# Graph attention layer with an 8192 x 8192 adjacency matrix on one core: first loads in one queue, W times the attention vector on TensorE, paired copies, and checks between the low parts

## The chip, the core and the metric

The kernel runs on one NeuronCore of a Trainium2 chip. The metric is the device time of one execution in microseconds (us), lower is better. A time is the median of several runs. One further execution was recorded by the hardware profiler, and all rows shown below are of that one.

## What is computed

```
h = relu(layernorm(x))                      # x: 8192 x 256, float32
H = h @ W_fc + b_fc                         # W_fc: 256 x 256
s_src = H @ w_att[:256];  s_dst = H @ w_att[256:]
scores = s_src[:, None] + s_dst[None, :] + b_att
scores = where(adj > 0, scores, -1e9)       # adj: 8192 x 8192, int32
alpha = softmax(scores, axis=1)
out = x + alpha @ H
```

In a row of scores s_src and b_att are constants, so the softmax depends on s_dst alone: with e = exp(s_dst - max), a row of alpha @ H is the sum over its neighbours j of e_j H_j, divided by the sum of their e_j.

## The kernel before, in words

**Stage 1** runs over 16 groups of 4 tiles, a tile being 128 rows of x. SP loads a group (`g_ext`, 512 KB). VectorE takes statistics of each tile (`group_statistics`, L660 and L663), ScalarE the square root (`deviation`, L536), VectorE a reciprocal with a Newton correction of five small dependent steps (`newton_step`, L670 to L682). The rows are then centred and scaled into `y`, tiles 0 and 1 of a group by VectorE (`centre`, L708), tiles 2 and 3 by ScalarE (L541). TensorE turns the group by 8 transposes of 128 x 128 (`turn` L368, `turn_by_tile` L379) into `turn_acc`, ScalarE copies them through a ReLU to `y_t` (`turned_half`, L547, two copies of 512 columns, with row sums read out), TensorE multiplies by `w_ext` (`times_w`, L388, two float32 matmuls of 258 columns for each tile), and ScalarE copies the products back over x in `g_ext` (`stored_g`, L555, two tiles at once). `w_ext` is W with two more columns, W times each half of the attention vector `w_att`; these columns are made by `weights()` on VectorE (L716, four products with a sum). The two columns of the product are s_dst and s_src of each row.

Meanwhile POOL loads the adjacency (L261, int32 to bf16, four pieces of 512 KB for each row tile of 128 rows), and once the last x group is there VectorE makes masks (`make_mask`, L757) and transposes them in blocks (`transpose_mask`, L762) in the gaps that the tables `STATS_AHEAD` and `EARLY_STEPS` set. Three row tiles must be ready (`FIRST_ROWS`) when stage 2 begins.

**Between the stages** the largest and least s_dst are found over all partitions (L808 to L820), e = exp(s_dst - max) is made (L617), scaled to `es` (L823), and stored in two float16 parts `e_high` and `e_low` (L824, L826). Each row e_j H_j is stored as the sum of a high and a low float16 part: ScalarE makes `high` (L622), VectorE `low` (`low_part`, L830). Five small steps (L874 to L882) decide whether the fast form may be used (`direct`); in this run it is.

**Stage 2** is 64 row tiles; each is 64 matmuls with `high_e` (L446, 258 columns, the last two being the parts of e) and 64 with `low` (L443). The first three row tiles run together, a tile of H at a time, as the parts become ready; the remaining 61 run one after the other, with an epilogue on VectorE (L836 to L854).

Every engine works through its own list in order and waits on semaphores. In the opening, TensorE first runs 44 transposes of the identity (`idle_turns`, L395) and 12 more behind the first group's turns. Its order for the first groups is:

```
            for g, before in ((0, GT - 1), (1, GT // 2)):
                times_w(g, g, end=before)
                turn_by_tile(g + 1, 1 - g)
                times_w(g, g, first=before)
```

Of the kernel before, what the change touches and what calls it, by code (L numbers as in the profile page):

```python
# [38 lines left out]
HIGH = PITCH  # L39

GT = 4
# [21 lines left out]
STATS_AHEAD = {2: (3,), 3: (4,), 4: (5,), 5: (6, 7), 6: (8,), 7: (9, 10), 8: (11, 12), 9: (13,), 10: (14,), 11: (15,)}  # L63
EARLY_STEPS = {9: 3, 10: 1, 11: 2, 12: 3, 13: 3, 14: 3, 15: 5}
# [12 lines left out]
WARM_FIRST, WARM_SECOND = 44, 12  # L77
# [10 lines left out]
def build(nc, x, adj, w_fc, b_fc, w_att, b_att, scratch, out):  # L88
    with ExitStack() as ctx:
# [14 lines left out]
        y_sums = sb("y_sums", [P, KH, NG])  # L104
# [6 lines left out]
        wa_b = sb("wa_b", [P, 2 * D])  # L111
        b_all = sb("b_all", [P, D])
# [32 lines left out]
        low, high = slots[:, :, 0:D], slots[:, :, HIGH:HIGH + D]  # L145
        high_e = slots[:, :, HIGH:HIGH + D + 2]
        e_high, e_low = slots[:, 0:NT, HIGH + D], slots[:, 0:NT, HIGH + D + 1]
# [10 lines left out]
        w_prod, w_sq = w_work[:, 0:2], w_work[:, 2]  # L158
# [15 lines left out]
        max_all = side_acc[:, 0, D:D + 1]  # L174
        one = ones_n[0:2]
        spare = side_acc[:, 1, 0:P]
        least_turned, least_all = turn_acc[0:2, 0, 0:2 * P], turn_acc[:, 0, 2 * P:2 * P + 2]
# [12 lines left out]
        units = sem("units")  # L190
        w_ready = sem("w_ready")
# [36 lines left out]
        summed_high = sem("summed_high")  # L228
# [37 lines left out]

        def is_direct(eng):
# [7 lines left out]
        def _(sp):  # L275
            sp.dma_start(g_ext[:, 0:DC, 0:D], x_groups[0][:, 0:DC]).then_inc(x_first_in, 16)
            sp.wait_ge(x_in[0], 16)
            for g in range(1, NG):
                sp.dma_start(g_ext[:, GT * g:GT * (g + 1), 0:D], x_groups[g]).then_inc(x_in[g], 16)

# [77 lines left out]
        def _(pe):  # L358
# [3 lines left out]
            def turn(g, k):  # L362
                pe.wait_ge(y_dve, DC * (g + 1))
                pe.wait_ge(y_act, (GT - DC) * (g + 1))
                wait(pe, yt_ready, KH * g)
# [5 lines left out]
            def turn_by_tile(g, k):  # L371
                wait(pe, yt_ready, KH * g)
# [9 lines left out]

            def times_w(g, k, first=0, end=GT):
                pe.wait_ge(yt_ready, KH * (g + 1))
# [17 lines left out]
            for g, before in ((0, GT - 1), (1, GT // 2)):  # L402
                times_w(g, g, end=before)
                turn_by_tile(g + 1, 1 - g)
                times_w(g, g, first=before)

# [5 lines left out]
            with pe.Fori(1, NG // 2 - 1) as w:  # L412
# [23 lines left out]
            pe.wait_ge(least_step, 2)  # L436
            nc.tensor.matmul(least_all, one, least_diag[:], start=True, stop=True).then_inc(least_all_ready, 1)
# [4 lines left out]
            def low_product(bank, slot, t):  # L442
                return nc.tensor.matmul(low_acc[:, bank, 0:D], turned_tile(slot, t), low[:, t], start=(t == 0), stop=(t == NT - 1))  # L443

            def high_product(bank, slot, t):
                return nc.tensor.matmul(acc[:, bank, 0:D + 2], turned_tile(slot, t), high_e[:, t], start=(t == 0), stop=(t == NT - 1))  # L446

            pe.wait_ge(transposed, FIRST_ROWS * F)
            pe.wait_ge(es_ready, 3)
            for t in range(HIGH_FIRST):  # L450
                pe.wait_ge(hi_ready, t + 1)
                for row in range(FIRST_ROWS):
                    high_product(row, row, t)
            for t in range(HIGH_FIRST):
# [10 lines left out]
            def direct_products():  # L465

                for first, end in PIECES:
                    pe.wait_ge(lo_dve, end)
                    for row in range(FIRST_ROWS):
                        for t in range(first, end):  # L470
                            mm_high = high_product(row, row, t)
                            mm_low = low_product(row, row, t)
                        if end == NT:
                            mm_high.then_inc(summed_high, 1)
                            mm_low.then_inc(summed, 1)

                def row_tile(i, bank, slot):
# [3 lines left out]
                    for t in range(NT):  # L481
                        mm = high_product(bank, slot, t)
                    mm.then_inc(summed_high, 1)
                    for t in range(NT):
                        mm = low_product(bank, slot, t)
# [39 lines left out]
        def _(act):  # L525
            act.dma_start(g_ext[:, DC:GT, 0:D], x_groups[0][:, DC:GT]).then_inc(x_in[0], 16)
            act.dma_start(w_ext[:, :, 0:D], w_fc.rearrange("(k p) d -> p k d", p=P)).then_inc(weights_in, 16)
            act.dma_start(wa_b[:], w_att.partition_broadcast(P)).then_inc(weights_in, 16)
            act.dma_start(b_all[:], b_fc.partition_broadcast(P)).then_inc(biases_in, 16)
            act.dma_start(shift_terms[:, 0:1], b_att.partition_broadcast(P)).then_inc(biases_in, 16)  # L530
# [25 lines left out]

            deviation(0)
# [6 lines left out]
            stored_g(0, 0)  # L564
            for n in range(DC, GT):
                centre(1, 1, n)
            turned_half(1, 1, 0)
            deviation(2)
            turned_half(1, 1, 1)
            stored_g(0, 1)  # L570
            for n in range(DC, GT):
                centre(2, 0, n)
            deviation(3)
            turned_y(2, 0)
            stored_g(1, 0)
            deviation(4)
            for n in range(DC, GT):
                centre(3, 1, n)
            stored_g(1, 1)
# [387 lines left out]
```

## Time and profile before

| what | value |
|---|---|
| median of 3 runs | 989.07 us (988.83 to 989.67) |
| the profiled execution, its own time | 989.91 us |
| its span, first to last instruction | 988.2 us |
| TensorE busy | 981.1 us (99%) |
| VectorE busy | 760.7 us (77%) |
| ScalarE busy | 87.4 us (9%) |
| mean DMA rate | 162 GB/s |

The median lies 0.84 us below the profiled execution's own time, and 1.7 us of that time lie outside the span. In the rows PE is TensorE, PEld its weight load, DVE VectorE, ACT ScalarE, POOL GpSimd; SPq and ACTq are the queues of SP and ScalarE. L388 is line 388 of the kernel. A time at the start of a row is in us from the start of the span.

### The profile page before, as it was taken

The page shows a single profiled execution, that of the slowest core. Times are in us where ns is not written, and L with a number is a line of the kernel's source. Part 1 is how long each engine was busy: PE and PEld are TensorE (multiplying, and loading weights), DVE is VectorE, ACT ScalarE, POOL GpSimd, SP SyncE. Part 2 cuts the span into 40 slices and gives each one's busy share as a digit, 9 for nine tenths or more (in the row PEclk, how much of TensorE's full clock was granted, in tenths as well). Part 3 has the DMA queues.
Part 4 walks back from the last instruction along what each step waited for, and adds up shares of the span by engine and source line. Part 5 has one row for each costly group of instructions (what it writes and reads, how often), then busy time and mean ns, then how long its engine had stood idle before and what let it go on. Part 6 is the DMA issues. An engine that isn't in the chain of part 4 may idle for free.

```text
span 988.2 us, 22430 instructions
## 1 busy us (share of the span) xinstructions
PE 981.1 (99%) x8648; PEld 873.8 (88%) x8648; DVE 760.7 (77%) x1431; ACT 87.4 (9%) x216; POOL 139.5 (14%) x262
## 2 busy tenths in 40 slices
PE   8999999999999999999999999999999999999998
PEld 7887888888888888888888888888888888888887
DVE  7999999997778777877787778777877778777611
ACT  5888500000000000000000000000000000000000
POOL 0310012111110111111111111111101110100000
PEclk9999999999999999999999999999999999999999
DMA  9999499999888888898889888988898889860000
GB/s 306 200 213 218 81 220 221 220 215 206 161 163 181 169 162 163 175 176 161 161 171 182 161 162 167 185 159 162 163 187 162 162 163 182 169 124 15 21 11 12
DMA packets 64487, 160.35 MB, mean 162 GB/s; under 512 B 6608, under 2 KB 31568, under 8 KB 64464
## 3 DMA queue, kind: packets, MB, share of 16 engines
q0 software_dynamic: 36864, 134.23, 71.1%
q1 hardware_dynamic: 26624, 24.91, 8.4%
q10 hardware_dynamic: 976, 0.92, 0.3%
q8 instruction: 12, 0.20, 0.1%
q14 instruction: 11, 0.09, 0.0%
HBM read 285.87 MB, written 8.39 MB: 298 GB/s over the span
## 4 chain that ended last, share of the span: by engine, by line
PE 99%; ACT 1%; issue 0%; DVE 0%; POOL 0%; ACTq 0%; DVEq 0%; POOLq 0%
PE acc L446 46%; PE low_acc L443 45%; PE acc L388 5%; PE low_acc L368 1%; PE low_acc L395 1%; PE low_acc L379 0%; ACT y_t L547 0%; ACT late L541 0%; ACT g_mem L555 0%; DVE late L854 0%; DVE g_mem L826 0%; DVE max_row L814 0%; ACT std L536 0%; ACT e L617 0%; PE low_acc L430 0%
## 5 line engine op out<-in xcount | busy, mean ns | idle before, releaser
L446 PE MATMUL acc<-g_mem,turned 128*128 128x258 f16 x4096 | 480.4, 273 | 0.5 <-DVE g_mem L826 0.5
L443 PE MATMUL low_acc<-g_mem,turned 128*128 128x256 f16 x4096 | 477.1, 273 | 0.0
L446 PEld LDWEIGHTS acc<-g_mem,turned 128*128 128x128 fp8e4 x4096 | 400.7, 98 | 50.5 <-issue 0.5
L443 PEld LDWEIGHTS low_acc<-g_mem,turned 128*128 128x128 fp8e4 x4096 | 400.8, 98 | 46.5
L757 DVE TENSOR_SCALAR mask<-raw 128x2048 fp8e4<-128x2048 bf16 x256 | 294.2, 1211 | 0.0
L762 DVE STREAM_TRANSPOSE turned<-mask 128x512 int32<-128x512 int32 x256 | 245.6, 1016 | 0.0
L261 POOL DMA_DIRECT2D raw<-adj x256 | 138.8, 544 | 730.2 <-DVE mask L757 659.2
L854 DVE SCALAR_TENSOR_TENSOR late<-low_acc,rden,late 128x256 f32<-128x256 f32 x64 | 31.0, 484 | 184.4 <-PE low_acc L443 183.8
L388 PE MATMUL acc<-w_ext,y_t 128*128 128x258 f32 x256 | 58.8, 381 | 0.6 <-ACT y_t L547 0.6
L388 PEld LDWEIGHTS acc<-w_ext,y_t 128*128 128x128 f32 x256 | 47.2, 190 | 7.5 <-ACT y_t L547 1.0
L849 DVE SCALAR_TENSOR_TENSOR late<-acc,rden,late 128x256 f32<-128x256 f32 x64 | 31.0, 484 | 2.2
L847 DVE SCALAR_TENSOR_TENSOR late<-late,lonely 128x256 f32<-128x256 f32 x64 | 29.8, 466 | 0.0
L660 DVE BATCH_NORM_STATS2 stats<-g_mem 128x6 f32<-128x256 f32 x64 | 25.1, 401 | 3.4 <-DMA g_mem<-x 3.4
L836 DVE TENSOR_TENSOR late<-late,b_all 128x256 f32<-128x256 f32 x64 | 26.7, 417 | 0.0
L622 ACT ACTIVATE g_mem<-g_mem,es (+1 forms) x64 | 26.0, 495 | 2.1 <-DVE g_mem L830 1.7
L830 DVE SCALAR_TENSOR_TENSOR g_mem<-g_mem,es (+1 forms) x64 | 25.7, 478 | 0.0
L838 DVE COPY e_sums<-acc 128x2 f32<-128x2 f32 x64 | 9.7, 152 | 20.8 <-PE acc L446 20.8
L555 ACT ACTIVATE g_mem<-acc 128x516 f32 (+1 forms) x32 | 19.2, 601 | 13.9 <-PE acc L388 12.3
L547 ACT ACTIVATE y_t<-low_acc 128x512 f32<-128x512 f32 x32 | 18.7, 593 | 2.9 <-PE low_acc L379 2.1
L541 ACT ACTIVATE late<-g_mem,neg_mean,rstd 128x256 f32 (+1 forms) x32 | 18.7, 596 | 1.9 <-DVE neg_mean L682 1.7
L843 DVE TENSOR_SCALAR den<-den,inv_bound 128x1 f32<-128x1 f32 x64 | 13.7, 214 | 2.3
L368 PE MATMUL low_acc<-ident,late 128*128 128x128 f32 x104 | 13.5, 273 | 0.6 <-ACT late L541 0.6
(75 smaller groups left out, 136.0 us busy)
## 6 DMA issues: line engine op xcount, KB each, us to landing
raw<-adj POOLq DMA_DIRECT2D x256, 512.0 KB, 9.1
late<-x SPq DMA_DIRECT2D x64, 128.0 KB, 7.6
out<-late SPq DMA_DIRECT2D x64, 128.0 KB, 6.9
g_mem<-x SPq DMA_DIRECT2D x15, 512.0 KB, 8.7
g_mem<-x ACTq DMA_DIRECT2D x1, 256.0 KB, 4.0
g_mem<-x SPq DMA_DIRECT2D x1, 256.0 KB, 3.7
w_ext<-L_gnn_W_fc ACTq DMA_DIRECT2D x1, 256.0 KB, 4.2
wa_b<-L_gnn_w_att ACTq DMA_DIRECT2D x1, 256.0 KB, 4.3
```

What stands on the lines that cost most here:

```text
L261: nc.gpsimd.dma_start(raw[q * QP:(q + 1) * QP, F * slot:F * (slot + 1)], adj_quarters[i, q]).then_inc(raw_in[slot], 16)
L388: mm = nc.tensor.matmul(g_acc[:, n, 0:NE], y_t[:, k, h, n * P:(n + 1) * P], w_ext[:, h], start=(h == 0), stop=(h == KH - 1))
L443: return nc.tensor.matmul(low_acc[:, bank, 0:D], turned_tile(slot, t), low[:, t], start=(t == 0), stop=(t == NT - 1))
L446: return nc.tensor.matmul(acc[:, bank, 0:D + 2], turned_tile(slot, t), high_e[:, t], start=(t == 0), stop=(t == NT - 1))
L622: nc.scalar.activation(high[:, t], g_ext[:, t, 0:D], ACT.Copy, scale=es[:, bass.ds(t, 1)]).then_inc(hi_ready, 1)
L757: nc.vector.tensor_scalar(mask[:, f], raw[:, F * slot + f], 0.0, None, ALU.is_gt, saturate=False).then_inc(masked, 1)
L762: nc.vector.transpose(turned[:, slot, :, f], words[:, f]).then_inc(transposed, 1)
L830: nc.vector.scalar_tensor_tensor(low[:, t], g_ext[:, t, 0:D], es[:, bass.ds(t, 1)], high[:, t], ALU.mult, ALU.subtract).then_inc(lo_dve, 1)
L836: nc.vector.tensor_tensor(shifted, x_res[:, n], b_all[:], ALU.add).then_inc(epi_step, 1)
L847: nc.vector.scalar_tensor_tensor(base, g_mean, lonely[:, 0:1], shifted, ALU.mult, ALU.add).then_inc(epi_step, 1)
L849: nc.vector.scalar_tensor_tensor(base, acc[:, n, 0:D], rden[:, 0:1], base, ALU.mult, ALU.add).then_inc(epi_step, 1)
L854: nc.vector.scalar_tensor_tensor(y_out[:, n], low_acc[:, n, 0:D], rden[:, 0:1], base, ALU.mult, ALU.add).then_inc(out_ready, 1)
```

## The change

1. **Loads.** The second half of group 0 and W move from ScalarE's queue to SP's, behind the first half; SP no longer waits for group 0 before it asks for group 1. The attention vector and the biases, spread over all partitions, follow behind group 3 on SP. ScalarE issues only two loads of 1 KB of the attention vector as rows (`wa_rows`).
2. **W times attention vector.** `weights()` is gone from VectorE. TensorE transposes W (4 blocks) and the vector's rows, ScalarE copies both out of PSUM (`w_turned`), TensorE makes the two columns with 4 matmuls 2 columns wide, ScalarE copies these to `w_ext` (`w_ready`).
3. **Idle turns.** 16 in place of 44 and 12.
4. **Copies by pairs.** In groups 0 and 1 (`PAIRED`) TensorE turns a pair of tiles into one bank (`turn_pair`) and ScalarE copies it with two copies of 256 columns (`turned_pair`), so that four copies stand for two. `times_w` waits for the pair it needs.
5. **Order.** TensorE's order is written out to group 5, the norms of W (L410, and their squares, L562) come after group 4 in place of group 1, and `STATS_AHEAD`, `EARLY_STEPS` and the place of `shift()` are new.
6. **Between the stages.** `high` and `low` change places in memory and the e parts go with `low_e` (258 columns, run first), `high` having 256. The exponential and `es` are made for 8 tiles first, then for the other 56. `e_low` and the last three checks stand between the first low parts on VectorE. `least_all` goes to a bank of `g_acc`, with a wait for the last `g_ready`.

```
-            sp.wait_ge(x_in[0], 16)
+            sp.dma_start(g_ext[:, DC:GT, 0:D], x_groups[0][:, DC:GT]).then_inc(x_in[0], 16)
+            sp.dma_start(w_ext[:, :, 0:D], w_fc.rearrange("(k p) d -> p k d", p=P)).then_inc(weights_in, 16)
...
+                if g == 3:
+                    sp.dma_start(wa_b[:], w_att.partition_broadcast(P)).then_inc(biases_in, 16)
...
             idle_turns(spare, WARM_FIRST)
-            turn_by_tile(0, 0)
-            idle_turns(spare, WARM_SECOND)
+            pe.wait_ge(weights_in, 48)
+            for h in range(KH):
+                for k in range(KH):
+                    nc.tensor.transpose(w_turned_acc[:, h, k], w_ext[:, k, h * P:(h + 1) * P], ident[:])
+            nc.tensor.transpose(wa_turned_acc, wa_rows[:], ident[0:2 * KH, 0:2 * KH]).then_inc(w_turned_psum, 1)
+            pe.wait_ge(w_turned, 2)
+            for k in range(KH):
+                for h in range(KH):
+                    mm = nc.tensor.matmul(w_columns[:, k], w_t[:, h, k * P:(k + 1) * P], wa_cols[:, h::KH], start=(h == 0), stop=(h == KH - 1))
+            mm.then_inc(w_columns_psum, 1)
+            turn_pair(0, 0)
+            turn_pair(0, 1)
             pe.wait_ge(w_ready, 1)
...
             deviation(0)
+            act.wait_ge(w_turned_psum, 1)
+            nc.scalar.activation(wa_cols[:], wa_turned_acc, ACT.Copy).then_inc(w_turned, 1)
+            nc.scalar.activation(w_t.rearrange("p h c -> p (h c)"), acc[:, 0], ACT.Copy).then_inc(w_turned, 1)
             for n in range(DC, GT):
                 centre(0, 0, n)
-            turned_y(0, 0)
-            act.wait_ge(weights_in, 32)
-            nc.scalar.activation(w_sq, w_ext[:, :, 0:D], ACT.Square).then_inc(w_sq_ready, 1)
+            turned_pair(0, 0)
+            act.wait_ge(w_columns_psum, 1)
+            nc.scalar.activation(w_ext[:, :, D:NE], w_columns, ACT.Copy).then_inc(w_ready, 1)
             deviation(1)
...
+            def turned_pair(g, m):
+                act.wait_ge(yt_psum, KH * g + m + 1)
+                for h in range(KH):
+                    nc.scalar.activation(y_t[:, g, h, 2 * m * P:2 * (m + 1) * P], turn_acc[:, m, 2 * h * P:2 * (h + 1) * P], ACT.Relu,
+                                         accum_out=y_sums[:, h, g + NG * m:g + NG * m + 1]).then_inc(yt_ready, 1)
...
-            nc.scalar.activation(e[:], g_ext[:, :, D], ACT.Exp, bias=neg_m[:, 0:1]).then_inc(e_ready, 1)
+            nc.scalar.activation(e[:, 0:SHIFT], g_ext[:, 0:SHIFT, D], ACT.Exp, bias=neg_m[:, 0:1]).then_inc(e_ready, 1)
+            nc.scalar.activation(e[:, SHIFT:NT], g_ext[:, SHIFT:NT, D], ACT.Exp, bias=neg_m[:, 0:1]).then_inc(e_ready, 1)
```

TensorE at the start of the program, before; `late` is the centred group `y`, `turned` a piece of the later mask memory that holds W's squares.

```order
L395 MATMUL low_acc<-ident 128x128 x44
L379 MATMUL low_acc<-ident,late 128x128 x8
L395 MATMUL low_acc<-ident 128x128 x12
L388 MATMUL acc<-w_ext,y_t 128x258 x6
L379 MATMUL low_acc<-ident,late 128x128 x8
L388 MATMUL acc<-w_ext,y_t 128x258 x6
L379 MATMUL low_acc<-ident,late 128x128 x8
L388 MATMUL acc<-w_ext,y_t 128x258 x4
L410 MATMUL low_acc<-turned,ones_n 128x256 x2
```

TensorE at the same place in the changed kernel, up to the turn of group 5 (here `turned` holds W transposed).

```order
L425 MATMUL low_acc<-ident 128x128 x16
L431 MATMUL acc<-ident,w_ext 128x128 x4
L432 MATMUL acc<-ident,wa_rows 128x4
L436 MATMUL acc<-wa_cols,turned 128x2 x4
L407 MATMUL low_acc<-ident,late 128x128 x8
L418 MATMUL acc<-w_ext,y_t 128x258 x6
L407 MATMUL low_acc<-ident,late 128x128 x4
L418 MATMUL acc<-w_ext,y_t 128x258 x2
L407 MATMUL low_acc<-ident,late 128x128 x4
L418 MATMUL acc<-w_ext,y_t 128x258 x6
L395 MATMUL low_acc<-ident,late 128x128 x8
L418 MATMUL acc<-w_ext,y_t 128x258 x6
```

The products with W now stand before the first turns of x, and group 1 is turned in two halves with one tile's product between them.

ScalarE at the start of the changed kernel, from the first deviation on.

```order
L589 ACTIVATE std<-mean_var,eps 128x4
L618 ACTIVATE wa_cols<-acc 128x4
L619 ACTIVATE turned<-acc 128x512
L594 ACTIVATE late<-g_mem,neg_mean,rstd 128x256 x2
L613 ACTIVATE y_t,y_sums<-low_acc 128x256 x2
L624 ACTIVATE w_ext<-acc 128x2x2
L589 ACTIVATE std<-mean_var,eps 128x4
L613 ACTIVATE y_t,y_sums<-low_acc 128x256 x2
```

Before, the first deviation was followed at once by the two centrings of group 0; now two copies for W stand between them, behind a wait for TensorE.

VectorE between the stages in the changed kernel, from the first `es` on.

```order
L892 TENSOR_SCALAR es<-e,e_scale 128x8
L894 TENSOR_SCALAR es<-e,e_scale 128x56
L895 TENSOR_SCALAR g_mem<-e 128x64
L943 TENSOR_SCALAR checks<-acc,neg_m 128x1
L945 TENSOR_SCALAR checks<-acc,row_shift 128x1
L947 SCALAR_TENSOR_TENSOR g_mem<-e,g_mem 128x64
L899 SCALAR_TENSOR_TENSOR g_mem<-g_mem,es 128x256
L950 SCALAR_TENSOR_TENSOR checks<-acc,checks 128x1
```

`e_low` (L947) has moved from ahead of the checks to behind the second of them, and the first low part (L899) from behind all five checks to behind two; the other three follow one by one after low parts.

## Rows read from the trace of the kernel before

**Rows 1.** The page, chain of waits that ended last: shares by engine, by line.

```profile
PE 99%; ACT 1%; issue 0%; DVE 0%; POOL 0%; ACTq 0%; DVEq 0%; POOLq 0%
```

**Rows 2.** The chain in order of time: start us, length us, what.

```profile
9.34 0.87 PE low_acc L379 x8
...
11.55 2.00 PE acc L388 x8
...
23.26 1.09 PE low_acc L368 x8
24.35 3.49 PE acc L388 x16
...
76.71 6.99 PE acc L388 x32
83.72 0.17 DVE extremes L811
...
86.99 1.52 PE acc L446 x12
```

**Rows 3.** DMA issues: line engine op xcount, KB each, median us to landing.

```profile
g_mem<-x SPq DMA_DIRECT2D x1, 256.0 KB, 3.7
w_ext<-L_gnn_W_fc ACTq DMA_DIRECT2D x1, 256.0 KB, 4.2
```

**Rows 4.** Timeline 0 to 31 us: start, busy us, engine line op; last the wait ahead.

```profile
1.41 0.51 ACTq L527 DMA_DIRECT2D w_ext<-L_gnn_W_fc  x1
...
4.59 0.75 DVE L660 BATCH_NORM_STATS2 stats<-g_mem 128x6 f32<-128x256 f32 x2 [3.43 <-DMA g_mem<-x]
...
6.45 0.30 ACT L536 ACTIVATE std<-mean_var,eps 128x4 f32<-128x4 f32 x1 [1.74 <-DVE mean_var L663]
...
7.66 0.73 DVE L708 TENSOR_SCALAR late<-g_mem,mean_var,rstd 128x256 f32<-128x256 f32 x2
7.78 1.10 ACT L541 ACTIVATE late<-g_mem,neg_mean,rstd 128x256 f32<-128x256 f32 x2 [1.03 <-DVE neg_mean L682]
8.31 0.42 DVE L716 CUSTOM_DVE_ANT_0 turned<-w_ext,wa_b 128x256 f32<-128x256 f32 x1
...
9.69 0.75 DVE L660 BATCH_NORM_STATS2 stats<-g_mem 128x6 f32<-128x256 f32 x2
...
10.14 0.60 ACT L547 ACTIVATE y_t<-low_acc 128x512 f32<-128x512 f32 x1 [1.26 <-PE low_acc L379]
...
16.21 0.29 ACT L536 ACTIVATE std<-mean_var,eps 128x4 f32<-128x4 f32 x1
...
18.21 0.71 DVE L708 TENSOR_SCALAR late<-g_mem,mean_var,rstd 128x256 f32<-128x256 f32 x2
```

**Rows 5.** Windows by the us: stretch, busy of each engine, granted clock, DMA, GB/s.

```profile
3.00:4.00 1.00, 1.00 (x6) 1.00 (x6) 0.00 (x0) 0.57 (x1) 0.00 (x0) 1.00 1.00 349
4.00:5.00 1.00, 1.00 (x7) 1.00 (x6) 0.41 (x2) 0.71 (x1) 0.00 (x0) 1.00 1.09 387
```

**Rows 6.** The idle turns alone, 1.6 to 4 us and 9.3 to 12: ns least/median/most.

```profile
L395 PE MATMUL low_acc<-ident x11: 421/421/477, 1.7 to 3.8; 128*128 128x128 f32 x11
...
L395 PE MATMUL low_acc<-ident x13: 272/273/273, 9.1 to 11.2; 128*128 128x128 f32 x13
```

**Rows 7.** Timeline 78 to 94 us, the end of stage 1 and between the stages.

```profile
78.82 3.83 DVE L762 STREAM_TRANSPOSE turned<-mask 128x512 int32<-128x512 int32 x4
...
85.45 0.41 ACT L617 ACTIVATE e<-g_mem,neg_m 128x64 f32<-128x64 f32 x1 [0.81 <-DVE neg_m L818]
...
86.25 8.09 ACT L622 ACTIVATE g_mem<-g_mem,es 128x256 f16<-128x256 f32 x20 [0.40 <-DVE es L823]
...
86.78 0.21 DVE L876 TENSOR_SCALAR checks<-low_acc,row_shift 128x1 f32<-128x1 f32 x1
...
87.48 6.48 DVE L830 SCALAR_TENSOR_TENSOR g_mem<-g_mem,es 128x256 f16<-128x256 f32 x16
...
92.42 0.10 PEld L446 LDWEIGHTS acc<-g_mem,turned 128*128 128x128 fp8e4 x1 [0.26 <-DVE g_mem L830]
```

More of the change, by code:

```diff
@@ L74 @@
 RSTD_STEPS = 5
[L77 removed]
+WARM_FIRST = 16
+PAIRED = 2
 EPI_STEPS = 8
@@ L381, in turn_by_tile, with turn_pair @@
                             mm.then_inc(yt_psum, 1)
+            def turn_pair(g, m):
+                wait(pe, yt_ready, copies_before(g - 1) + KH * (m + 1) if g else 0)
+                for n in range(2 * m, 2 * m + 2):
+                    if n < DC:
+                        pe.wait_ge(y_dve, DC * g + n + 1)
+                    else:
+                        pe.wait_ge(y_act, (GT - DC) * g + n - DC + 1)
+                    for h in range(KH):
+                        mm = nc.tensor.transpose(turn_acc[:, m, (2 * h + n % 2) * P:(2 * h + n % 2 + 1) * P], y[:, g, n, h * P:(h + 1) * P], ident[:])
+                mm.then_inc(yt_psum, 1)
             def times_w(g, k, first=0, end=GT):
-                pe.wait_ge(yt_ready, KH * (g + 1))
+                if isinstance(g, int) and g < PAIRED:
+                    pe.wait_ge(yt_ready, copies_before(g) + KH * ((end + 1) // 2))
+                else:
+                    pe.wait_ge(yt_ready, copies_before(g + 1))
                 for n in range(first, end):
@@ L397, in _ @@
             idle_turns(spare, WARM_FIRST)
-            turn_by_tile(0, 0)
-            idle_turns(spare, WARM_SECOND)
-            pe.wait_ge(w_ready, 1)
[L402 to L405, printed above, removed]
+            pe.wait_ge(weights_in, 48)
[10 more added lines that the diff above has]
+            turn_pair(0, 1)
+            pe.wait_ge(w_ready, 1)
+            times_w(0, 0, end=2)
+            times_w(0, 0, first=2, end=3)
+            turn_pair(1, 0)
+            times_w(0, 0, first=3)
+            turn_pair(1, 1)
+            times_w(1, 1, end=2)
+            times_w(1, 1, first=2, end=3)
+            turn_by_tile(2, 0)
+            times_w(1, 1, first=3)
+            times_w(2, 0, end=2)
+            turn_by_tile(3, 1)
+            times_w(2, 0, first=2)
+            times_w(3, 1, end=1)
+            turn_by_tile(4, 0)
+            times_w(3, 1, first=1)
+            turn(5, 1)
+            times_w(4, 0)
             pe.wait_ge(w_sq_ready, 1)
@@ L411, in _ @@
             mm.then_inc(norms_psum, 1)
-            with pe.Fori(1, NG // 2 - 1) as w:
+            turn(6, 0)
+            times_w(5, 1)
+            with pe.Fori(3, NG // 2 - 1) as w:
                 for k in range(2):
@@ L709, in centre @@
                                             ALU.subtract, ALU.mult).then_inc(y_dve, 1)
[L711 to L720 removed]
             def shift():
[L724 to L725 removed]
+                dve.wait_ge(biases_in, 48)
                 for j in range(2):
@@ L777, in _ @@
             centre(0)
-            weights()
             group_statistics(1)
@@ L782, in _ @@
             group_statistics(2)
+            shift()
+            newton_all(2)
+            centre(2)
+            group_statistics(3)
             done = 0
-            for g in range(2, NG):
+            for g in range(3, NG):
                 ahead = STATS_AHEAD.get(g, ())
```

134 lines of the change are left out of this document (77 added, 57 removed).

## The prediction, made before the changed kernel was run

> **What bounds the kernel now.** I read the chain that ended last first: 99% of it is TensorE [rows 1]. So only two things move the time: TensorE's work, and the moments when it has none or does filler. The 64 row tiles keep the same matmuls in each (the 258 columns move from the high to the low product), and the last wait of their weight loads that I find is at 92.42 [rows 7]; I count no change behind it. What is left is the opening and the passage between the stages.
>
> From the chain in order of time I take TensorE's prices at full pace: 8 transposes of a group 0.87 us, a group's product with W 3.49 [rows 2]. Stage 1's first product starts at 11.55, its last ends at 76.71 + 6.99 = 83.70. Between lie 15 turns (13.1), 16 products (55.8) and the norms, 4 matmul records of 256 columns, about 0.87: 69.8 us of work in 72.15. So TensorE idles 2.35 us there, all before 23.26: from there the chain is TensorE alone. The gap from 83.72 to 86.99 is the passage. The chance of a gain is then: start the first product earlier than 11.55, lose less behind it, shorten the passage.
>
> **First loads.** Statistics of x wait for the first 256 KB until 4.59 [rows 4], 3.7 us after their issue, while ScalarE's queue carries two more loads of 256 KB [rows 3]. The DMA engines moved 349 and 387 GB/s in the fourth and fifth us [rows 5], so 256 KB cost 0.7 us, and the first load was shared out with others. In one queue in the order of use I put the first half at 4.1, the second at 4.7, and W third at 5.35; before, W was asked for at 1.41 [rows 4] and landed 4.2 later [rows 3], at 5.6. Bounds for the x chain: 0 (the sharing cost nothing) to 0.7 us earlier (its whole transfer). I take 0.5, since it was the second of two about equal shares. Squares, scales and y then come 0.5 earlier on VectorE: y of tiles 0 and 1 from 7.66 [rows 4] to 7.15, both done at 7.9.
>
> **W times attention vector.** VectorE loses four products, 8.31 to 9.69, 1.4 us [rows 4]; with the earlier loads, group 1's statistics start at 7.75 in place of 9.69. TensorE gets 4 transposes, a small one and 4 matmuls 2 columns wide. The trace has none of these; the nearest are the transposes, 0.11 each (0.87 / 8), and the W products, 0.44 each (3.49 / 8). A load of weights is paid whole in either case, so 2 columns cost between 0.11 and 0.44; I take 0.22, two weight loads at the transposes' pace. At the opening the idle transposes take 421 ns against 272 later [rows 6] and start every 0.21 us against 0.11: the clock is then at its half level (1.2 of 2.4 GHz), though the granted clock column prints 1.00 there [rows 5]. So: 16 idle turns, 1.66 to 5.07; turns of W at 5.4 to 6.35 (slow); ScalarE's copies 6.5 to 7.25 (a 512 column copy is 0.60, [rows 4]); matmuls 7.3 to 8.2 (fast).
>
> The added wait stands in ScalarE's queue ahead of the centring of tiles 2 and 3; these go from 7.78 [rows 4] to 7.25, so the wait is hidden by 0 to 0.1 us only. If W lands late by more, they are late with it, and behind them all copies.
>
> **Copies by pairs.** TensorE turns pair 0 at 8.2 to 8.65. Before, a group's copies ran 10.14 to 11.3 (two of 0.58 with their read-out) and W's product began at 11.55. A copy of 256 columns is not in the trace from PSUM; between 0.29 (half) and 0.58 (no saving). The nearest rows are centrings of 256 columns at 0.49 pitch; I take 0.38 with the read-out. Two copies end at about 9.5, the copy of W's columns (0.2) at 9.65. **First product: 9.7 in place of 11.55.** Price: two groups have two copies more, at 0.2 us each 0.8 us on ScalarE, which is not the bound there.
>
> **Gaps behind it.** I laid the three queues side by side with these prices. Groups 0 and 1 fit without a gap: group 1's y comes at 11.2 to 12, TensorE wants it at 12.3. Then TensorE meets four: 0.47 us behind the turn of group 2 (its two copies take 1.25, one tile's product covers 0.87); 0.58 at the turn of group 3, since its square root stands behind group 2's copies on ScalarE, and from the root to the centring are 2.0 us where the Newton steps stand between statistics (16.21 to 18.21, [rows 4]); 0.43 at the turn of group 4 and 0.41 at that of group 5, where ScalarE centres last. Sum 1.9 us, against 2.35 before. Stage 1 then ends at 9.7 + 69.8 + 1.9 = 81.4, **2.3 us earlier**. Moving the norms changes no work.
>
> **What covers it.** VectorE has to have the third row tile's transposes done by then. It ends them at 78.82 + 3.83 = 82.65, 1.05 us before TensorE's last product [rows 2, 7]. By the same side-by-side it is 1.7 us ahead from group 7 on, so it ends at about 80.9, and the last group's maxima need it at 81.4. That cover is thin, half a us. `EARLY_STEPS` puts 7 steps behind group 15 in place of 5, with the sum unchanged.
>
> **The passage.** The exponential of 64 columns takes 0.41 [rows 7] and one of 4 values 0.30 [rows 4]; with 8 tiles first, ScalarE starts its high parts some 0.2 us earlier than 86.25. But TensorE's last wait in the passage is at 92.42, for VectorE's twelfth low part [rows 7]. Low parts come every 0.405 us (6.48 / 16) from 87.48; behind L876 at 86.78 stood three dependent checks of 0.2 each. Now `e_low` (0.3), the low parts and three small steps (0.08 each, pipelined) follow it: part 3 starts at 86.86 + 0.3 + 3 x 0.405 + 0.24 = 88.62 against 88.70. Gain 0.1 us; bounds 0 and 0.26, the whole wait. The start of the first high products is worth nothing by itself.
>
> **Sum:** 2.3 + 0.1 = 2.4 us. The profiled execution had 989.91 (span 988.2), so 987.5; the median 989.07 lies 0.84 lower: **986.7 us**. A measurement of this kernel tells a difference from about 0.2%, 2.0 us; the forecast lies just beyond, at 0.24%.
>
> **A rule against the shorter warm-up.** The idle transposes alone took the matmul rows from 421 to 272 ns, somewhere between the two stretches of [rows 6]; the side-by-side takes about 6.5 us. The Trainium skill, "TensorE: Matmul & The Clock Gate", section "Part 4: PE-mode transpose", states that transposes do not count as busy for the clock gate as other matmuls do, so that full rate doesn't engage for them. By that rule neither 16 nor 56 idle turns would do anything, and the clock would rise only with the products. The trace disagrees: nothing but transposes ran before the rise.
>
> **Rivals.**
> - *The clock rises later.* Before, TensorE was busy without a break from 1.66 until the rise; now it has breaks at 5.1 to 5.4 and 6.35 to 7.3. If it stays at half clock until about 10, the 4 narrow matmuls and the turns cost 0.9 + 0.45 more on the path, product one starts at 11.05, and 1.05 us of the gain is left: 988.0. For it: fewer matmuls ahead. Against it: TensorE is still busy most of the time to 8.7. 18%.
> - *Slower: half clock through the opening.* The clock rises only some 5 us into the dense products (as it took 1.66 to 6.5 before), at 16 us. Place: the products with W, 0.87 a tile at full pace, at twice that, 1.75. By 16 us TensorE would have done 2.8 tiles and one turn; before it had done 4 tiles and two turns by then. That is 1.9 us behind, and about 1 comes back from smaller gaps: 990.0. It turns slower than before from a rise later than some 14 us; if it rose at 18, 991. The rule above would give this one, its premise contradicted by the trace. 6%.
> - *VectorE takes over the end of stage 1.* One idle us of it more than I count, for example at group 6 where it waits for ScalarE's root, and TensorE's maxima wait: 1.1 to 1.4 us of gain left, 987.8. For it: cover of half a us. Against: it has 1.4 us less to do. 12%.
> - *Fewer gaps.* My copies are too dear, or the 1.9 us mostly vanish: 985.5. 9%.
> - *The change does not do what it says:* W lands no earlier in one queue, at 6 or later, and holds ScalarE: start at 10.4, about 987.6. Counted with the first and third rivals, 3% on top.
>
> **How the numbers follow.** The forecast has 52%, with 0.7 us to either side for the unknown prices (copy 0.2 each, narrow matmuls 0.5, loads 0.5). Its part under 987.1 is two thirds, 35 points; fewer gaps give 9: faster by over 0.2% 0.44. Slower by over 0.2%, above 991.0: half of the slow rival, 0.03. The rest, 0.53, is within 0.2%. The range runs from 985.3 to 988.9: it leaves out the slow rival, some of the first, and the best of the gaps.
>
> **What would show it.** Right: first x statistics near 4.1, the first 258 column product near 9.7, products and turns without other releasers from about 29 on, end of stage 1 near 81.4, high parts 0.2 us sooner after the exponential, the wait at the twelfth low part little changed, row tiles at the same pace. Wrong: matmul rows of 421 ns behind 8 us (clock), an idle VectorE between groups 6 and 15 and a maximum that TensorE's last product does not release (VectorE), ScalarE idle at its first copy of W past 7 us (loads), or any row tile that waits in stage 2.

## The result, and the profile after

| kernel | median of 5 runs | lowest to highest |
|---|---|---|
| before | 989.55 us | 988.83 to 989.92 |
| changed | 994.56 us | 994.19 to 995.15 |

The ratio is 1.0054, with a 95% interval of 1.0043 to 1.0066: slower by 5.0 us, well outside the range of the prediction. The profiled execution took 994.19 us with a span of 992.5, against 988.2 before. These two differ by 4.3 us and not by 5.0, since this one is the shortest of its five and the other near the longest; the rows below account for the 4.3.

The page of the changed kernel, its chain by engine, where [rows 1] had TensorE 99%:

```profile
PE 91%; DVE 1%; ACT 0%; issue 0%; DVEq 0%; ACTq 0%
```

The chain in order of time (start us, length us, what) says what the shares do not. It is followed back only to 76.50, so the 91% say nothing of the opening; new is that VectorE's transposes end stage 1.

```profile
83.96 3.74 DVE turned L830 x4
...
133.66 7.04 PE low_acc L498 x64
140.69 6.99 PE acc L501 x64
```

The kernel before, in the same view:

```profile
129.42 7.04 PE acc L446 x64
136.46 6.99 PE low_acc L443 x64
```

Stage 2 is innocent: a row tile takes 7.04 + 6.99 us in both kernels, and the fourth one already starts 4.24 us late. The loss lies ahead of it, and the opening is the first half. The timeline of the changed kernel (start us, busy us, engine line op, last the wait ahead):

```profile
3.80 0.75 DVE L740 BATCH_NORM_STATS2 stats<-g_mem 128x6 f32<-128x256 f32 x2 [2.64 <-DMA g_mem<-x]
...
5.96 0.30 ACT L589 ACTIVATE std<-mean_var,eps 128x4 f32<-128x4 f32 x1 [2.91 <-DVE mean_var L743]
...
6.76 0.66 PE L431 MATMUL acc<-ident,w_ext 128*128 128x128 f32 x4 [1.43 <-DMA w_ext<-L_gnn_W_fc]
...
7.17 0.73 DVE L788 TENSOR_SCALAR late<-g_mem,mean_var,rstd 128x256 f32<-128x256 f32 x2
...
7.68 0.59 ACT L619 ACTIVATE turned<-acc 128x512 f32<-128x512 f32 x1
8.16 1.09 ACT L594 ACTIVATE late<-g_mem,neg_mean,rstd 128x256 f32<-128x256 f32 x2
...
8.33 1.22 PE L436 MATMUL acc<-wa_cols,turned 128*128 128x2 f32 x8 [0.75 <-ACT turned L619]
8.89 0.75 DVE L740 BATCH_NORM_STATS2 stats<-g_mem 128x6 f32<-128x256 f32 x2 [0.99 <-DMA g_mem<-x]
...
9.41 1.95 PE L407 MATMUL low_acc<-ident,late 128*128 128x128 f32 x8
...
10.54 0.38 ACT L613 ACTIVATE y_t<-low_acc 128x256 f32<-128x256 f32 x1 [1.29 <-PE low_acc L407]
...
11.52 5.01 PE L418 MATMUL acc<-w_ext,y_t 128*128 128x258 f32 x12 [0.17 <-ACT w_ext L624]
```

x comes at 3.80, 0.3 us before the forecast, and its centring at 7.17, as forecast. W comes at 6.76, 1.4 us later than forecast; ScalarE, which waits for it, centres tiles 2 and 3 at 8.16. The 8 turns of group 0 take 1.95 us and 12 product records 5.01. The same rows in the timeline of the kernel before:

```profile
9.17 1.04 PE L379 MATMUL low_acc<-ident,late 128*128 128x128 f32 x8
...
11.55 2.85 PE L388 MATMUL acc<-w_ext,y_t 128*128 128x258 f32 x12
```

The windows of the changed kernel (stretch, busy of PE, PEld, DVE, ACT and POOL, granted clock, DMA share, GB/s):

```profile
4.00:5.00 1.00, 1.00 (x7) 0.93 (x5) 0.82 (x4) 0.00 (x0) 0.00 (x0) 1.00 0.72 183
5.00:6.00 1.00, 0.34 (x2) 0.00 (x0) 0.85 (x5) 0.04 (x1) 0.00 (x0) 1.00 0.94 299
6.00:7.00 1.00, 0.24 (x2) 0.24 (x3) 0.61 (x4) 0.25 (x1) 0.00 (x0) 1.00 0.71 211
...
9.00:10.00 1.00, 1.00 (x7) 1.00 (x7) 1.00 (x5) 0.25 (x1) 0.00 (x0) 0.54 1.08 382
12.00:13.00 1.00, 1.00 (x4) 0.72 (x3) 0.90 (x6) 0.70 (x3) 0.00 (x0) 0.50 0.57 172
15.00:16.00 1.00, 1.00 (x4) 0.74 (x4) 0.86 (x5) 0.60 (x1) 0.00 (x0) 0.55 1.09 386
16.00:17.00 1.00, 1.00 (x8) 0.90 (x7) 0.07 (x1) 0.00 (x1) 0.00 (x0) 1.00 1.09 369
```

The granted clock falls to 0.50, the lower of the two levels (1.2 GHz), at about 9 us and is back at about 16. In the sixth and seventh us TensorE had been busy a third and a quarter of the time. The fifth us also moved only 183 GB/s, where [rows 5] has 387 with two queues in use.

The second half of the loss is on VectorE. Two rows of its timeline in the changed kernel:

```profile
35.84 0.72 DVE L788 TENSOR_SCALAR late<-g_mem,mean_var,rstd 128x256 f32<-128x256 f32 x2
39.01 0.42 DVE L804 TENSOR_REDUCE w_norm_sq<-low_acc 128x1 f32<-128x256 f32 x1 [2.45 <-PE low_acc L462]
```

In the program for group 6, VectorE stops for the norms of W, which TensorE now makes behind group 4's products. The change had moved this reader too, but only from group 4 to group 6, while TensorE's two products went from behind group 1 to behind group 4. The end of stage 1, the timeline of the changed kernel again:

```profile
79.68 7.14 PE L418 MATMUL acc<-w_ext,y_t 128*128 128x258 f32 x32
...
83.88 3.83 DVE L830 STREAM_TRANSPOSE turned<-mask 128x512 int32<-128x512 int32 x4
...
87.76 0.15 DVE L877 TENSOR_REDUCE extremes<-g_mem 128x1 f32<-128x62 f32 x1
...
87.96 0.27 PE L475 MATMUL low_acc<-ident,extremes 128*1 128x128 f32 x1 [1.14 <-DVE extremes L877]
...
89.56 0.16 DVE L887 TENSOR_SCALAR neg_m<-low_acc 128x1 f32<-128x1 f32 x1 [0.20 <-PE low_acc L484]
...
90.49 3.30 ACT L700 ACTIVATE g_mem<-g_mem,es 128x256 f16<-128x256 f32 x8
```

TensorE's last product ends near 86.8 instead of 83.7. The transposes end at 87.7 instead of 82.65 [rows 7], and TensorE waits 1.14 us for the maximum behind them. So VectorE, which had 1.05 us to spare, now ends stage 1.

### The profile page after: what moved, and what is told of

Same layout as the page of the kernel before. It is cut to its first block, busy times and chain, and to the rows that moved or that the text cites. A ratio compares the mean times of both kernels' runs of the same rounds, so it can differ in the third digit from the quotient of the medians.

```text
span 992.5 us, 22325 instructions
## 1 busy us (share of the span) xinstructions
PE 981.7 (99%) x8621; PEld 870.4 (88%) x8621; DVE 760.1 (77%) x1424; ACT 88.8 (9%) x228; POOL 139.4 (14%) x262
## 4 chain that ended last, share of the span: by engine, by line
PE 91%; DVE 1%; ACT 0%; issue 0%; DVEq 0%; ACTq 0%
PE low_acc L498 45%; PE acc L501 45%; DVE turned L830 1%; DVE mask L825 0%; ACT g_mem L700 0%; DVE late L923 0%; DVE max_row L883 0%; PE low_acc L484 0%; ACT e L694 0%; PE low_acc L477 0%; DVE least L878 0%; DVE es L892 0%; DVE neg_m L887 0%; DVE ones_n L875 0%; DVE y_sum L819 0%
## 5 line engine op out<-in xcount | busy, mean ns | idle before, releaser
L498 PE MATMUL low_acc<-g_mem,turned 128*128 128x258 f16 x4096 | 480.3, 273 | 0.0
L501 PE MATMUL acc<-g_mem,turned 128*128 128x256 f16 x4096 | 477.4, 273 | 0.3 <-ACT g_mem L700 0.3
L418 PE MATMUL acc<-w_ext,y_t 128*128 128x258 f32 x256 | 61.1, 391 | 0.5 <-ACT y_t L600 0.4
L899 DVE SCALAR_TENSOR_TENSOR g_mem<-g_mem,es (+1 forms) x64 | 25.9, 476 | 0.1
L907 DVE COPY e_sums<-low_acc 128x2 f32<-128x2 f32 x64 | 9.7, 152 | 20.8 <-PE low_acc L498 20.8
L608 ACT ACTIVATE g_mem<-acc 128x516 f32<-128x516 f32 (+1 forms) x32 | 19.2, 600 | 13.8 <-PE acc L418 11.2
L594 ACT ACTIVATE late<-g_mem,neg_mean,rstd 128x256 f32<-128x256 f32 (+1 forms) x32 | 18.5, 596 | 2.4 <-DVE neg_mean L762 2.3
L600 ACT ACTIVATE y_t<-low_acc 128x512 f32<-128x512 f32 x28 | 16.4, 594 | 2.2 <-PE low_acc L384 1.2
L910 DVE TENSOR_SCALAR den<-e_sums 128x1 f32<-128x1 f32 x64 | 13.1, 204 | 0.0
```

Source lines behind the costliest of these rows:

```text
L418: mm = nc.tensor.matmul(g_acc[:, n, 0:NE], y_t[:, k, h, n * P:(n + 1) * P], w_ext[:, h], start=(h == 0), stop=(h == KH - 1))
L498: return nc.tensor.matmul(low_acc[:, bank, 0:D + 2], turned_tile(slot, t), low_e[:, t], start=(t == 0), stop=(t == NT - 1))
L501: return nc.tensor.matmul(acc[:, bank, 0:D], turned_tile(slot, t), high[:, t], start=(t == 0), stop=(t == NT - 1))
L899: nc.vector.scalar_tensor_tensor(low[:, t], g_ext[:, t, 0:D], es[:, bass.ds(t, 1)], high[:, t], ALU.mult, ALU.subtract).then_inc(lo_dve, 1)
```

## The experiments

Theory A: the fall of the clock costs about half of the 5.0 us, and VectorE's wait for the norms the other half. Rival B: only one of them counts, the other being hidden behind it. Rival C: the passage or the later biases cost something. Differences below are of medians, against runs of the kernel before on the same chip.

**Filling TensorE's breaks.** On the changed kernel, ten more idle turns first, and 11 in the breaks:

```
-WARM_FIRST = 16
+WARM_FIRST, WARM_W, WARM_COPIES = 26, 7, 4
...
+            idle_turns(spare, WARM_W)
             pe.wait_ge(w_turned, 2)
...
+            idle_turns(spare, WARM_COPIES)
             pe.wait_ge(w_ready, 1)
```

> The changed kernel with TensorE kept at work in the opening: 26 idle turns in place of 16, 7 more while ScalarE copies W out of PSUM, 4 more before the first product. If the clock is the root (TensorE's clock fell to half from about 9 to 16 us), 128x128 transposes stay at 272 ns and the first products at about 380 ns from 8 us on, the first square root of group 2 comes some 2.5 us earlier, stage 1 ends near 83 us for TensorE and near 85 for VectorE, and the time falls by 2.5 to 4 us, to 990.5 to 992. If the clock is a side matter and VectorE's waits for other reasons bound the end of stage 1, the rows are fast but the time stays within 1 us of the changed kernel's 994.6.

Measured 991.81 against 989.44, ratio 1.0023 (1.0014 to 1.0033). The clock stays at 1.00. Timeline, TensorE, of this kernel:

```profile
7.26 0.70 PE L431 MATMUL acc<-ident,w_ext 128*128 128x128 f32 x4
...
11.43 2.86 PE L418 MATMUL acc<-w_ext,y_t 128*128 128x258 f32 x12
```

The product starts only 0.1 us sooner than without the edit, since the 26 idle turns themselves reach to 7.26, but it runs in 2.86 us. Half of the loss is gone, as expected. VectorE's wait of 2.4 us for the norms stands as it was, and VectorE still ends stage 1:

```profile
85.74 0.27 PE L477 MATMUL low_acc<-ident,extremes 128*1 128x128 f32 x1 [1.17 <-DVE extremes L879]
```

**The norms one group later on VectorE.** On the changed kernel:

```
-                if g == 6:
+                if g == 7:
                     largest_norm()
```

> The changed kernel with one edit: VectorE takes the largest norm of W behind group 7 in place of group 6. In the changed kernel VectorE stood still for 2.45 us there, waiting for TensorE's norms. If VectorE's own list bounds the end of stage 1, removing this wait brings the end forward by up to 1.1 us (then TensorE's last product, at 86.5 us, takes over) and the time falls by 0.7 to 1.2 us, to about 993.5. If VectorE would only wait elsewhere (for a square root, or for the masks' input), the time stays at 994.6 within 0.4.

Measured 991.80 against 989.44, 1.0022 (1.0012 to 1.0032). That is 2.8 us below the changed kernel where at most 1.2 were expected, a miss: the wait had held up TensorE as well, whose last product now ends at 85.7 and not at 86.8. The wait has gone, and in this kernel's timeline TensorE is once more what releases the maxima:

```profile
11.47 4.70 PE L418 MATMUL acc<-w_ext,y_t 128*128 128x258 f32 x12 [0.17 <-ACT w_ext L624]
...
85.76 0.16 DVE L880 TENSOR_REDUCE extremes<-acc 128x1 f32<-128x2 f32 x1 [0.32 <-PE acc L418]
```

The clock still falls (0.50 in the tenth and thirteenth us). Of nine executions seven took 991.5 to 992.0 and two 989.9 and 990.0. The profiled one belongs to the seven. Why the two were shorter stays open: their mean granted clock is recorded as 0.998, against 0.997 in six of the seven and 1.000 in one, so nothing shows that the clock held in them.

**The passage alone.** Part 6 of the change on the kernel before (the exchange of `high` and `low`, 8 tiles first, the later checks):

```
-            nc.scalar.activation(e[:], g_ext[:, :, D], ACT.Exp, bias=neg_m[:, 0:1]).then_inc(e_ready, 1)
+            nc.scalar.activation(e[:, 0:SHIFT], g_ext[:, 0:SHIFT, D], ACT.Exp, bias=neg_m[:, 0:1]).then_inc(e_ready, 1)
+            nc.scalar.activation(e[:, SHIFT:NT], g_ext[:, SHIFT:NT, D], ACT.Exp, bias=neg_m[:, 0:1]).then_inc(e_ready, 1)
```

> The kernel before with part 6 of the change alone (high and low exchanged, exponential in two pieces, e_low and three checks between the low parts). My theory of the passage: ScalarE's first high part 0.2 us sooner behind the exponential, the wait for the twelfth low part little changed, the time 0 to 0.26 us under that of before, which no comparison of these can tell from nothing. The rival, that the exchange or the split costs something in the passage or in the row tiles, would show as 0.3 us or more above before.

Measured 989.31 against 989.44, 0.9999 (0.9990 to 1.0008): no loss. The chain has the fourth row tile's matmuls at 129.40 with the maxima at 83.83, against 129.42 and 83.72 before, so 0.13 us shorter between two single executions.

**Few idle turns alone.** On the kernel before:

```
-WARM_FIRST, WARM_SECOND = 44, 12
+WARM_FIRST, WARM_SECOND = 16, 0
```

> The kernel before with 16 idle turns in place of 44 and none behind the first group's turns, nothing else. If the shorter warm-up alone lets the clock fall, TensorE's rows are slow (421 ns transposes, 258 column products near 660) for some us between 9 and 16, stage 1 ends 1.5 to 3.5 us later and the time is 990.5 to 993. If the clock fell only because W's products with their waits broke up the opening, this kernel stays within 0.5 us of before.

Measured 991.16 against 989.44, 1.0021 (1.0012 to 1.0030). Timeline, TensorE, of this kernel:

```profile
1.66 3.67 PE L395 MATMUL low_acc<-ident 128*128 128x128 f32 x16 [1.66 <-POOL ident L335]
8.14 1.48 PE L379 MATMUL low_acc<-ident,late 128*128 128x128 f32 x8 [2.81 <-DVE late L708]
10.85 5.30 PE L388 MATMUL acc<-w_ext,y_t 128*128 128x258 f32 x12 [1.23 <-ACT y_t L547]
```

The first product starts 0.7 us earlier than in the kernel before, and the kernel is 1.7 us slower; the granted clock is 0.50 from the tenth us to the fifteenth. The first turns of x start 1.03 us earlier too, at 8.14, for the idle turns had held them up. The chain of the kernel before runs through them:

```profile
1.66 7.68 PE low_acc L395 x44
```

So their removal did free the path, and the products behind lost more by the clock than that was worth. The 28 turns ahead and the 12 behind were taken out together, so neither has a price of its own.

**Both repairs.** The two edits together, on the changed kernel.

> The changed kernel with both repairs, the filled opening (26, 7 and 4 idle turns) and the largest norm behind group 7. If the half clock and VectorE's wait for the norms are the whole loss, they add up: 994.6 less twice 2.75 is 989.1, no change against before, and the rest of the change is worth nothing by itself. If they overlap (both act through VectorE's lag), it stays at 990.5 or above. If they hid a gain of the other parts, it comes under 988.

Measured 989.47 against 989.37, 1.0002 (0.9993 to 1.0011). The table puts the four kernels side by side (us over the kernel before):

| | norms at group 6 | norms at group 7 |
|---|---|---|
| breaks in TensorE | 5.0 (the change) | 2.4 |
| breaks filled | 2.4 | 0.1 |

Each cause costs 2.3 to 2.6 us whichever way the other stands. Theory A holds and rival B falls. Of rival C the passage falls, by its own run; the later biases were not tested alone. They cost no more than the rest of the change gains, but VectorE does wait 0.64 us for them here, and 1.1 with the filled opening alone. And nothing is gained, although the first product starts 0.67 us earlier than before. Timeline, TensorE, of the kernel with both repairs:

```profile
10.88 2.85 PE L418 MATMUL acc<-w_ext,y_t 128*128 128x258 f32 x12
...
20.22 2.01 PE L418 MATMUL acc<-w_ext,y_t 128*128 128x258 f32 x8 [0.37 <-ACT y_t L602]
22.60 1.10 PE L395 MATMUL low_acc<-ident,late 128*128 128x128 f32 x8 [0.37 <-DVE late L790]
...
30.74 1.06 PE L384 MATMUL low_acc<-ident,late 128*128 128x128 f32 x8 [0.32 <-issue]
```

Stage 1 ends at about 83.3 (maxima at 83.31). Take 10.88 and 69.8 us of work from it and 2.6 us of gaps are left, against 2.35 before and 1.9 forecast.

**The loads on two queues, with both repairs.** Half of x and W go back to ScalarE's queue:

```
-            sp.dma_start(g_ext[:, DC:GT, 0:D], x_groups[0][:, DC:GT]).then_inc(x_in[0], 16)
-            sp.dma_start(w_ext[:, :, 0:D], w_fc.rearrange("(k p) d -> p k d", p=P)).then_inc(weights_in, 16)
...
+            act.dma_start(g_ext[:, DC:GT, 0:D], x_groups[0][:, DC:GT]).then_inc(x_in[0], 16)
+            act.dma_start(w_ext[:, :, 0:D], w_fc.rearrange("(k p) d -> p k d", p=P)).then_inc(weights_in, 16)
```

> The kernel of both repairs, with the second half of group 0 and W back on ScalarE's queue, SP asking for group 1 at once. My theory: one queue moved 183 GB/s in the fifth us where two had moved 387, so W came at 6.8 us and group 1 at 8.9 to 9.3; with two queues W comes near 5.7 and group 1 near 8, the first product at 10.4 in place of 11.4, and the time falls by 0.5 to 1.2 us, to about 988.4. Rival: the rate is low because SP asks for group 1 too early, whichever queue W is in; then W still comes at 6.5 or later and the time stays at that of both repairs.

Measured 990.61 against 989.37, 1.0011 (1.0002 to 1.0020), where 988.4 was expected. The DMA engines moved 329 to 368 GB/s between 3 and 7 us, but x was there only at 4.83, and W's block of transposes waited for the 1 KB loads of the vector that stood last in the queue (8.01). The first product fell back to 12.14.

A variant in which SP also waits for group 0 before it asks for group 1:

> As the two-queue kernel, and SP waits for group 0 before it asks for group 1, as in the kernel before. By the rival (group 1's early request is what delays W) W comes at 5.6 here and not in the two-queue kernel without the wait; group 1 comes at about 9.1 in both theories. The first product at 10.4, group 1's statistics at 9.2; time 988.4 to 989 by either.

Measured 990.25 against 989.37, 1.0009 (1.0000 to 1.0018), again a miss. The first product is at 10.31, the earliest of all, and the time is no better. The start is not all due to the loads: the same 26 idle turns took 4.74 us in this execution and 5.31 in that of both repairs, and W's transposes followed them without a wait in either. The profiled execution, at 992.03 the longest of eleven, shows a new wait for the mask's input, whose loads POOL asks for behind the last group of x:

```profile
DVE mask L828 <- DMA raw<-adj: 2.6, 1, 2.6
```

**SP's wait alone.** The kernel before without `sp.wait_ge(x_in[0], 16)`:

> The kernel before without SP's wait for the first group (part 1 of the change in its smallest form). If asking for group 1 at once is harmless, x and W come as before (4.6 and 5.6 us) and the time is 989.5 within 0.3. If it takes bandwidth from the first loads, statistics start later than 4.6 or group 0's second half comes late, and the time rises by 0.3 to 1 us.

Measured 989.68 against 989.37, 1.0004 (0.9995 to 1.0013): that part of the change is worth nothing by itself.

**W alone on ScalarE's queue,** with both repairs, behind the two small loads:

> The kernel of both repairs with W alone back on ScalarE's queue, behind the two small loads of the attention vector; both halves of group 0 stay on SP. In the two-queue kernel the small loads stood last and held W's first transpose until 8.0 us. If two queues do carry more at once and the order was the fault there, W's transposes start at 5.7 or earlier than 6.2, the first product at 10 to 10.4, and the time is 988.2 to 989. If W still comes at 6.5 or later, or group 1 then comes later than 9.3, the time stays at 989.5 or rises.

Measured 990.01 against 989.52, 1.0006 (0.9997 to 1.0015). The first product fell to 11.35. This told little of W: it had landed when the 26 idle turns ended at 7.26, and they hid when. So the two next ones used 19 idle turns, with W on ScalarE's queue and, to compare, on SP's:

> The kernel with W on ScalarE's queue behind the two small loads, with 19 idle turns in place of 26: there the 26 turns themselves, at half clock, reached to 7.3 us and hid when W came. Now W's first transpose waits for W. If two queues bring W sooner, it starts at 5.6 to 6.0, the first product at 9.7 to 10.1, and the time is 988.5 to 989.3. If not, it starts at 6.4 to 6.8 and the time is about 989.5 to 990.

> The kernel of both repairs (all first loads in SP's queue) with 19 idle turns in place of 26. W's first transpose waits for W, which came at 6.4 to 6.8 us in the two kernels that showed it, so the first product is at 10.5 to 10.9, as with 26. The clock should hold in most executions; the time is 989.2 to 989.8. A median over 990 with two levels among the executions would say that the break ahead of W is long enough to let the clock fall in some.

On ScalarE's queue: 994.34 against 989.39, 1.0042 (1.0026 to 1.0058), one of six executions at 989.78 and the others above 992.9. On SP's: 989.44 against 989.39, 1.0003 (0.9994 to 1.0011), one of eleven at 992.28. The first expectation (988.5 to 990) was a miss. TensorE's timeline with W on ScalarE's queue:

```profile
8.34 1.11 PE L430 MATMUL acc<-ident,w_ext 128*128 128x128 f32 x4 [2.36 <-DMA w_ext<-L_gnn_W_fc]
...
12.69 1.95 PE L406 MATMUL low_acc<-ident,late 128*128 128x128 f32 x8
...
15.28 3.88 PE L417 MATMUL acc<-w_ext,y_t 128*128 128x258 f32 x12
```

and with W on SP's:

```profile
6.24 0.66 PE L431 MATMUL acc<-ident,w_ext 128*128 128x128 f32 x4 [0.27 <-DMA w_ext<-L_gnn_W_fc]
...
10.38 2.87 PE L418 MATMUL acc<-w_ext,y_t 128*128 128x258 f32 x12
...
17.77 1.14 PE L395 MATMUL low_acc<-ident,late 128*128 128x128 f32 x8 [0.16 <-DVE late L790]
...
22.54 1.10 PE L395 MATMUL low_acc<-ident,late 128*128 128x128 f32 x8 [0.37 <-DVE late L790]
```

In this execution W on ScalarE's queue lands 2.1 us later than on SP's, not earlier; with 26 idle turns it was there by 7.26 on the same queue, so its arrival there is not fixed. Behind the break of 2.36 us TensorE runs at half pace, W's transposes in 1.11 us and not in 0.66, and the first product starts at 15.28. The time is as long as that of the original change, by another sum. The second fence answers another question: its first product starts 0.5 us earlier than with 26 idle turns, but the turn of group 2 gains 0.17, the turn of group 3 is at 22.54 in place of 22.60, and stage 1 ends no sooner (maxima at 83.36). The timeline of the same kernel shows what VectorE did ahead of the turn of group 2:

```profile
15.45 0.43 DVE L797 CUSTOM_DVE_ANT_0 turned<-b_all,wa_b 128x256 f32<-128x256 f32 x1 [0.81 <-DMA shift_terms<-L_gnn_b_att]
```

This is `shift()`, which the change had moved ahead of group 2's centring, while its biases went behind group 3's load. It is the fault of the norms again, small; no run here takes it away, so what it costs is not shown.

**Ten more idle turns alone,** with the norms at group 7 and no turns in the breaks behind W:

> The changed kernel with the largest norm behind group 7 and 26 idle turns ahead of W, but no idle turns in the two waits behind them. If a warm-up up to W's arrival is enough, the clock holds and the time is that of both repairs, 989.5. If the breaks behind it (0.8 us before the narrow matmuls, 0.5 before the first product) let it fall, rows are slow from about 9 or 12 us on for some us and the time is 990.5 to 991.8, the latter being the changed kernel with the norm moved alone.

Measured 989.55 against 989.52, 1.0006 (0.9997 to 1.0015), in two clusters: seven of eleven executions from 988.76 to 989.81, one at 990.40, three from 991.17 to 991.44. The profiled one (989.55) kept the clock, with TensorE idle for 0.75 us ahead of the narrow matmuls and 0.58 ahead of the product. The mean granted clock is recorded as 0.998 in the three and as 1.000 in the other eight, which with the times says that it fell in the three. With the 11 turns in these breaks as well, all eleven executions lay between 988.97 and 990.36.

No kernel was faster than the one before by more than the measurement tells.

## Why the prediction was wrong

Two steps failed and make the loss. "Moving the norms changes no work" left out a wait of VectorE that costs 2.3 to 2.6 us. "Matmuls 7.3 to 8.2 (fast)", and all products behind them at full pace, left out a fall of the clock that costs as much. Two terms were mis-sized and take the forecast gain away: W's arrival and the gaps. With both faults mended stage 1 ends at 83.3, where 81.4 was forecast and the kernel before has 83.7.

**x, and W times the attention vector.** Right were y of tiles 0 and 1 at 7.17 (forecast 7.15), the copy of 0.59, and the four narrow matmuls, 0.9 us from the first to the turns that follow where the clock holds (8.31 to 9.22 with both repairs). Copies of 256 columns follow one another every 0.37 us with their read-out, against the 0.38 chosen. The first statistics came at 3.80, 0.79 earlier than before and just past the bound of 0.7; y gained only 0.5, since the third tile's statistics waited for the second load until 4.81.

**W's arrival.** The term "W third at 5.35" was mis-sized. It came at 6.76, and at 6.2 to 6.8 in the variants. I took 0.7 us for each further load in the queue from a rate of 349 to 387 GB/s, but that rate was of two queues; with one, the fifth us had 183. The next group's load came late likewise: VectorE waited for it to 8.89, and to 9.23 with both repairs, where 7.75 stood in the forecast. With the clock held and 19 idle turns, where W's transposes go as soon as W lands, the first product starts at 10.38; "9.7" was 0.7 too early. The rival on the loads had the mechanism and was given 3%.

**The clock.** The steps "turns of W at 5.4 to 6.35 (slow)" and "matmuls 7.3 to 8.2 (fast)" let the clock rise once and stay. It did rise: the transposes of W follow one another at 0.13 us, and nothing but transposes had run. By the Trainium skill, "TensorE: Matmul & The Clock Gate", section "Part 4: PE-mode transpose", they would not have raised it; in this trace too they did. But it fell again at about 9 us, behind the breaks that W's late arrival (1.43 us) and ScalarE's copies (0.75) made. The rival "half clock through the opening" had the mechanism, with the return at 16 us; its price, 990.0, was 1.8 us short of the 991.8 measured with the norms repaired, and it was given 6%. I had weighed it as a late rise, and named the breaks only as what might delay it, not as what might end it. Taking idle turns out of the kernel before, with nothing else changed, shows the same fall: they were the cover of the products behind them, and my sum has their removal at nothing.

**Moving the norms.** "Moving the norms changes no work" is the step that failed outright. It is true of TensorE, and beside the point: their reader on VectorE stands in the program of group 6, and is reached 2.45 us before TensorE has made them. That wait in VectorE's list delays all behind it. I had written that VectorE's cover is half a us and named group 6 as the place where it could be lost, but put ScalarE's root there and not this semaphore.

**Gaps behind the first product.** Forecast 1.9 us whatever the start. In the repaired kernels they are 2.6 (start 10.88) and 3.2 (start 10.38: 83.36 less 10.38 less 69.8). TensorE meets the turn of group 3 at the same time in both, where it waits for VectorE's y, and with a start at 10.38 it already waits at the turn of group 2. Later starts do count: with the first product at 11.06, 11.35 and 12.14 (26 turns alone, W on ScalarE's queue, two queues) the maxima came at 83.50, 83.97 and 84.62. VectorE's lateness has three waits behind it in the kernel of both repairs: 1.48 us for group 1's load, 0.64 for the biases and 0.64 for ScalarE's root of group 3. My side-by-side had the third; which of them sets the end was not tested. So even with both faults mended the 0.7 to 1.2 us gained at the opening shrink to 0.4 at the end of stage 1, and with the passage 0.5 in the span (987.7 against 988.2, the latter near the longest of its kind), below what the medians resolve.

**The passage** fits: 0.1 forecast, 0.13 between the two traces, too little for the medians. The high parts came 0.12 us sooner behind the exponential where 0.2 was forecast, the last wait is still that for VectorE's low part (0.24 us at 92.40), and the row tiles kept their pace.

Three of my rivals, taken as alternatives, came together. W's lateness made the longest of the breaks behind which the clock fell, but no run has W on time with 16 idle turns; with that break filled and the two shorter ones left, the clock still fell in three of eleven executions. Their chances were added up as if at most one could happen, and the range held no case with two. Open remain why one queue with all the loads moved so much less in the fifth us, and why W, behind two loads of 1 KB on ScalarE's queue, landed at 8.3 us in one execution and by 7.26 in another.

## What to carry to other kernels

Filler work on TensorE is not free to remove, even where the path runs through it: look at what break it leaves, and at the durations of the rows behind that break. When a product, or a load, moves later in one engine's list, find its reader in the other engines' lists and compare the two times before calling the move free. An earlier start counts only up to the next place where the engine waits for another, so follow the gain to that place.

## What the hardware showed that was not expected

- The clock's fall is not the same in every execution of one kernel: with TensorE idle for 0.75 and 0.58 us the times lay in two clusters about 2 us apart (around 989.2 and 991.3), and the recorded mean clock is 0.998 in the three long ones and 1.000 in all others.
- The clock's rise is not fixed either. The same 26 idle turns from 1.66 us on took 4.74, 5.31, 5.49 and 5.78 us in different profiled executions, so the start of a product behind them moves by up to a microsecond without any edit.
- The granted clock column can print 1.00 while the rows run at half pace. With W on ScalarE's queue and 19 idle turns it printed 1.00 in the thirteenth and in the sixteenth us, while 8 turns took 1.95 us. Durations of equal rows are the safer reading.
- One queue with all the first loads behind each other moved 183 to 234 GB/s in the fifth us. With half of group 0 and W on a second queue it was 287 to 391, with W alone there 218 and 262.
